# Centring expert 0's first weights instead of the tokens, in a fused gated transformer block on 8 cores

**Trace summary.** How to read it: one execution, slowest core, us unless ns; L and a number is a source line. 1 busy time by engine, 2 the same in 40 slices (tenths; PEclk the granted TensorE clock), 3 DMA queues, 4 the chain that set the end, 5 groups by cost and what they waited for, 6 DMA issues and landing times.

```text
span 55.5 us, 1243 instructions; the slowest of 8 cores (54.8 to 55.5 us)
## 1 busy us (share of the span) xinstructions
PE 49.6 (89%) x431; PEld 39.9 (72%) x431; DVE 28.1 (51%) x102; ACT 21.6 (39%) x60; POOL 19.4 (35%) x69
## 2 busy tenths in 40 slices
PE   2999999998999979998899399889999999999930
PEld 0448767887897958655485295369999899999910
DVE  2032358387917569402407872544864766448630
ACT  4402030199543525454344923717431421430400
POOL 5773737996003682784030002130357100000000
DMA  0496899999999999998300000000000000000001
GB/s 0 98 133 179 241 295 313 326 316 292 293 297 332 305 302 297 320 234 245 89 9 0 0 0 0 0 0 0 0 0 6 0 12 0 0 0 0 0 0 47
DMA packets 5638, 6.91 MB, mean 124 GB/s; under 512 B 672, under 2 KB 3872, under 8 KB 5632
## 3 DMA queue, kind: packets, MB, share of 16 engines
q1 hardware_dynamic: 5632, 6.84, 43.8%
HBM read 6.77 MB, written 0.07 MB: 123 GB/s over the span
## 4 chain that ended last, share of the span: by engine, by line
PE 73%; DVE 10%; ACT 6%; issue 3%; POOL 2%; DVEq 0%; ACTq 0%
PE ps L692 16%; PE ps L707 11%; PE ps L414 5%; PE ps L404 4%; PE ps L650 4%; PE ps L666 3%; ACT square L743 3%; PE ps L498 2%; DVE mx L881 2%; PE ps L527 2%; POOL rstd L290 2%; PE ps L551 2%; PE ps L425 2%; PE ps L531 2%; ACT gT L752 2%
## 5 line engine op out<-in xcount | busy, mean ns | idle before, releaser
L692 PE MATMUL ps<-XT,ew 128*128 128x128 f32 x76 | 9.8, 277 | 0.0
L692 PEld LDWEIGHTS ps<-XT,ew 128*128 128x128 f32 x76 | 9.0, 192 | 0.1
L290 POOL TENSOR_TENSOR rstd<-sumsq,neghalf 128x1 f32<-128x1 f32 x6 | 3.3, 552 | 11.4 <-ACT square L743 11.4
L707 PE MATMUL ps<-ew,am 128*128 128x128 f32 (+1 forms) x48 | 6.7, 280 | 0.0
L707 PEld LDWEIGHTS ps<-ew,am 128*128 128x128 f32 (+1 forms) x48 | 6.0, 191 | 0.3 <-issue 0.2
L414 PE MATMUL ps<-zeros 128*128 128x512 bf16 x14 | 5.0, 487 | 1.0 <-DVE zeros L856 1.0
L1010 DVE TENSOR_TENSOR am<-ps,sg 128x384 f32<-128x384 f32 x4 | 2.2, 558 | 3.2 <-PE ps L692 2.5
L1001 DVE SCALAR_TENSOR_TENSOR X<-ps,wexp,X 128x128 f32<-128x128 f32 x8 | 2.8, 345 | 1.4 <-POOL wexp L399 0.8
L414 PEld LDWEIGHTS ps<-zeros 128*128 128x128 bf16 x14 | 1.5, 116 | 2.6 <-issue 1.1
L854 DVE TENSOR_TENSOR YN<-ps,rstd 128x128 f32<-128x128 f32 x3 | 0.9, 292 | 4.5 <-POOL rstd L290 4.5
L809 ACT ACTIVATE sg<-ps 128x256 f32<-128x256 f32 x4 | 1.5, 384 | 3.5 <-PE ps L692 2.0
(11 more groups left out here) (237 smaller groups left out, 109.3 us busy)
## 6 DMA issues: line engine op xcount, KB each, us to landing
ew<-in_w SPq DMA_DIRECT2D x4, 384.0 KB, 8.8
ew<-in_w SPq DMA_DIRECT2D x4, 320.0 KB, 8.3
ew<-in_w SPq DMA_DIRECT2D x8, 128.0 KB, 6.0
mlp<-in_mlp SPq DMA_DIRECT2D x1, 521.0 KB, 6.8
dense_wt<-in_dense SPq DMA_DIRECT2D x1, 512.0 KB, 8.4
qw<-in_qw SPq DMA_DIRECT2D x1, 384.0 KB, 5.3
ew<-in_w SPq DMA_DIRECT2D x8, 48.0 KB, 7.5
late<-in_late SPq DMA_DIRECT2D x1, 273.0 KB, 7.9
```

Of the source, the lines that this page charges most:

```text
L290: return g.tensor_tensor(power(name)[0], src, exponent[:], ALU.pow)
L692: last = pe.matmul(dst, ew1[:, e // 2, at:at + 128], XT[:], start=True, stop=True)
L707: last = pe.matmul(ps[:, B_OE + e % 2, 0:D], am[0:kn_, e % 2, j, :], ew2[0:kn_, e, j, :], start=(i == 0), stop=(i == NCHUNK - 1))
```

**Old kernel.**

| | us |
|---|---|
| time, median of 3 runs | 57.33 |
| the profiled execution's own time | 57.22 |
| its span, first to last instruction, slowest core (core 2) | 55.5 |
| spans of the 8 cores | 54.8 to 55.5 |
| TensorE busy in the span | 49.6 (89%) |
| VectorE / ScalarE / GpSimd busy | 28.1 / 21.6 / 19.4 |
| last dense product ends, by the chain | 33.78 |
| x4 (X) written by VectorE | 34.93 to 35.28 |
| normalised x4 transposed, from PE's start (37.49) to ScalarE's copy (37.80) | 0.31 |
| expert 1's hidden product starts (L692) | 38.41 |
| wexp complete on GpSimd (L399, 42.98 for 0.26) | 43.24 |

**Computes.**

```python
x = x + tanh(g_xattn[0]) * L0_xattn(layernorm(x), ctx)            # x: 16 x 64 x 128
x = x + tanh(g_ffn[0])   * L0_ffn(layernorm(x))                   # three quantized + LoRA blocks
x = x + tanh(g_xattn[1]) * L1_xattn(layernorm(x), ctx, ctx, mask) # its last step: out = att @ dense_w + dense_b; layernorm(out) * g + b
x = x + tanh(g_ffn[1])   * L1_ffn(layernorm(x))

def L1_ffn(x):                            # 8 experts, top 2, 128 -> 2 x 352 -> 128
    logits = x @ gate_w.T
    top_w, top_i = top_k(softmax(logits), 2);  top_w /= sum(top_w)
    for e in range(8):
        h = x @ w1[e]
        oe = (silu(h[:, :352]) * h[:, 352:]) @ w2[e]
        out += sum(where(top_i == e, top_w, 0)) * oe
    return out
```

**Change tried.** Expert 0's first weights (two halves of 384 columns) are multiplied by the centring matrix on TensorE, one half before the dense product and one behind it, and copied by ScalarE to `w1c`. The raw x4 is then only transposed, and ScalarE instead of VectorE copies it. Sums, bias and Square of x4 go; its moments come from `bn_stats` and `bn_aggr` on VectorE. `max` and `max_index` read the logits from PSUM, `max` ahead of expert 0's activation, and the difference of the two maxima moves to GpSimd, as do some constants. The zero matmuls ahead of x4 go from 6 to 3, those ahead of the first transpose (`X1_TAIL`, 128 columns each) from 3 to 1; two memsets and one constant matrix go.

```diff
-IDLE = dict(x1=6, q1T_sb=1, x4=6, x4T=1)
-X1_TAIL = 3
+IDLE = dict(x1=6, q1T_sb=1, x4=3, x4T=1)
+X1_TAIL = 1
...
+B_W1C = (1, 3)
+GATE0 = NCHUNK * 128
...
-            g.memset(center_diag[:, 2:3], -1.0 / D)
-            g.memset(eps_x4[:], float(np.sqrt(MOE_EPS / D)))
...
-            g.affine_select(mean_diag[:], center_diag[:, 2:3].to_broadcast([128, D]), [[-1, D]], ALU.is_equal, 0.0, base=0, channel_multiplier=1
-                            ).then_inc(M["mean_set"], 1)
+            g.tensor_scalar(half_gate[:, 0:1], tg[:, 3:4], 0.5, 1.0, ALU.mult, ALU.mult)
+            g.tensor_scalar(half_gate[:, 1:2], tg[:, 3:4], -0.5, 1.0, ALU.mult, ALU.mult)
...
+            pool.wait_ge(M["top"], 1)
+            g.tensor_tensor(dl[:], top[:, 0:1], top[:, 1:2], ALU.subtract).then_inc(M["dlog"], 1)
+            pool.wait_ge(M["dlog"], 1)
...
-            g.tensor_scalar(tw[:, 0:1], th[:], 0.5, 0.5, ALU.mult, ALU.add)
-            link(g.tensor_scalar(tw[:, 1:2], th[:], -0.5, 0.5, ALU.mult, ALU.add))
-            link(g.tensor_scalar(tw[:], tw[:], tg[:, 3:4], 1.0, ALU.mult, ALU.mult))
+            g.tensor_scalar(tw[:, 0:1], th[:], half_gate[:, 0:1], half_gate[:, 0:1], ALU.mult, ALU.add)
+            link(g.tensor_scalar(tw[:, 1:2], th[:], half_gate[:, 1:2], half_gate[:, 0:1], ALU.mult, ALU.add))
...
+            def centered_w1(u):
+                pe.matmul(ps[:, B_W1C[u], 0:GATE0], center[:], ew1[:, 0, GATE0 * u:GATE0 * u + GATE0], start=True, stop=True).then_inc(F["w1c"], 1)
+
+            pe.wait_ge(ld_w1[0], 16)
+            centered_w1(0)
             pe.wait_ge(M["dense_w_sb"], 1)
...
-            keep_clock(B_Q1, "x4")
+            centered_w1(1)
+            keep_clock(B_R4, "x4")
 
             pe.wait_ge(M["x4s"], 1)
-            pe.matmul(bank(B_X4C), X[:], ident[:], start=True, stop=False)
-            pe.wait_ge(M["mean_set"], 1)
-            pe.wait_ge(M["x4_sum"], 1)
-            pe.matmul(bank(B_X4C), x4_sum[:].to_broadcast([TOK, D]), mean_diag[:], start=False, stop=True).then_inc(F["x4c"], 1)
+            transpose(bank(B_X4C), X[:]).then_inc(F["x4c"], 1)
             keep_clock(B_R4, "x4T")
+            pe.wait_ge(M["w1c_sb"], 2)
             pe.wait_ge(M["x4c_sb"], 1)
...
-                    last = pe.matmul(ps[:, u, TOK * j:TOK * j + TOK], ew1[:, 0, D * (NCHUNK * u + j):D * (NCHUNK * u + j) + D], XC[:], start=True, stop=True)
+                    last = pe.matmul(ps[:, u, TOK * j:TOK * j + TOK], w1c[:, D * (NCHUNK * u + j):D * (NCHUNK * u + j) + D], XC[:], start=True, stop=True)
...
+            def w1_copy(u):
+                act.wait_ge(F["w1c"], u + 1)
+                a.copy(w1c[:, GATE0 * u:GATE0 * u + GATE0], ps[:, B_W1C[u], 0:GATE0]).then_inc(M["w1c_sb"], 1)
+
+            w1_copy(0)
             act.wait_ge(F["dense"], 1)
             sum_squares("dense", bank(B_DENSE), eps_dense[:])
-            a.activation(x4_sum[:], xd_sum[:], ACT.Identity, bias=xb_sum[:], scale=r_dense).then_inc(M["x4_sum"], 1)
-            a.activation(x4_bias[:], x4_sum[:], ACT.Identity, bias=eps_x4[:], scale=-MEAN_SCALE).then_inc(M["x4_bias"], 1)
-            sum_squares("x4", X[:], x4_bias[:])
+            w1_copy(1)
+            act.wait_ge(F["x4c"], 1)
+            a.copy(XC[:], bank(B_X4C)).then_inc(M["x4c_sb"], 1)
...
-            v.tensor_reduce(xb_sum[:], XB[:], axis=AX.X, op=ALU.add)
...
-            v.tensor_reduce(xd_sum[:], XD[:], axis=AX.X, op=ALU.add).then_inc(M["xd_sum"], 1)
...
-            link(v.tensor_scalar(x4_mean[:], x4_sum[:], 1.0 / D, None, ALU.mult))
-            dve.wait_ge(F["x4c"], 1)
-            v.tensor_copy(XC[:], bank(B_X4C)).then_inc(M["x4c_sb"], 1)
-            r_x4, n_x4 = power("x4")
-            dve.wait_ge(M["ln_power"], n_x4)
-            v.tensor_scalar(XN[:], X[:], x4_mean[:], r_x4, ALU.subtract, ALU.mult).then_inc(M["x4"], 1)
+            dve.wait_ge(M["x4s"], 1)
+            stats("x4", X[:])
+            normalize("x4", XN[:], X[:]).then_inc(M["x4"], 1)
...
+            dve.wait_ge(F["gate"], 1)
+            v.max(top[:], bank(B_GATE, E)).then_inc(M["top"], 1)
             activate(0)
+            dve.wait_ge(M["top"], 1)
+            v.max_index(topi[:], top[:], bank(B_GATE, E)).then_inc(M["topi"], 1)
             lent(0)
-
-            dve.wait_ge(F["gate"], 1)
-            link(v.tensor_copy(lg[:], bank(B_GATE, E)))
-            link(v.max(top[:], lg[:]))
-            v.tensor_tensor(dl[:], top[:, 0:1], top[:, 1:2], ALU.subtract).then_inc(M["dlog"], 1)
-            v.max_index(topi[:], top[:], lg[:]).then_inc(M["topi"], 1)
```

More of the change, by code:

```diff
@@ L63 @@
                        ("gate", E), ("lg_rows", D), ("lb_rows", D))
[L67 to L71, removed]
+STATS = ["x1", "k1", "v1", "x2", "x4"]
+SUMSQ = ["y0", "y1", "y2", "q1", "dense"]
+LN_EPS = {"x1": 1e-5, "k1": 1e-6, "v1": 1e-6, "x2": 1e-5, "x4": 1e-5}
+FFN_EPS, LA_EPS = 1e-5, 1e-6
 POWERS = ["x1", "k1", "v1", "x2_std", "x2", "y0", "y1", "y2", "q1", "dense", "x4"]
-IDLE = dict(x1=6, q1T_sb=1, x4=6, x4T=1)
-X1_TAIL = 3
+IDLE = dict(x1=6, q1T_sb=1, x4=3, x4T=1)
+X1_TAIL = 1
 B_SC, B_ST = (0, 1, 2, 3), (4, 5, 6, 7)
@@ L142, in flamingo @@
         one = sb("one", [128, 1])
-        center_diag = sb("center_diag", [128, 3])
-        mean_diag = sb("mean_diag", [128, D])
+        center_diag = sb("center_diag", [128, 2])
         neghalf = sb("neghalf", [128, 1])
@@ L153, in flamingo @@
         eps_dense = sb("eps_dense", [128, 1])
-        eps_x4 = sb("eps_x4", [128, 1])
         dummy = sb("act_dummy", [1, 4])
@@ L199, in flamingo @@
         XD = sb("XD", [TOK, D])
[L200 to L204, removed]
+        w1c = sb("w1c", [D, 2 * GATE0])
         XC = sb("XC", [D, TOK])
@@ L213, in flamingo @@
         scaled_eps = sb("scaled_eps", [TOK, 1])
-        lg = sb("lg", [TOK, E])
         top = sb("top", [TOK, 8])
@@ L220, in flamingo @@
         tw = sb("tw", [TOK, 2])
+        half_gate = sb("half_gate", [TOK, 2])
         oh = sb("oh", [TOK, 2, E])
@@ L234, in flamingo @@
             "x1T", "k", "q", "v", "scores", "mxT", "k1v1", "shifted", "lora", "heads", "fold", "headsT", "late2", "dense_w", "up", "w0cc", "rx", "down", "prod", "x2T",
-            "y", "odd", "kv", "x2nT", "yT", "q1", "q1T", "norm", "att", "dense", "x4c", "r4", "x4T", "gate", "h", "oe")}
+            "y", "odd", "kv", "x2nT", "yT", "q1", "q1T", "norm", "att", "w1c", "dense", "x4c", "r4", "x4T", "gate", "h", "oe")}
         M = {n: sem(n) for n in (
@@ L239, in flamingo @@
             "up_sb", "x2", "x2T_sb", "x2n", "y0s", "h_sb", "resT_sb", "yn", "gT_sb", "scaled_eps", "q1n", "q1T_sb", "knvn", "kp_sb",
-            "kvx_sb", "slot_norm", "att_sb", "dense_w_sb", "xb", "xd", "xd_sum", "x4_sum", "x4_bias", "x4s", "x4c_sb", "r4_sb", "gR_sb", "sgR_sb", "mean_set", "gated_gb", "x4", "x4T_sb", "dlog", "topi", "wexp", "tanh_gate", "silu", "act_sb", "oe_read",
+            "kvx_sb", "slot_norm", "att_sb", "dense_w_sb", "xb", "xd", "x4s", "w1c_sb", "x4c_sb", "r4_sb", "gR_sb", "sgR_sb", "gated_gb", "x4", "x4T_sb", "top", "dlog", "topi", "wexp", "tanh_gate", "silu", "act_sb", "oe_read",
             "ln_var", "ln_sumsq", "ln_power", "lent_sb")}
@@ L387, in _ @@
             g.tensor_tensor(sgR[LAST:128, :], sg[LAST:128, 0, 2], R4[LAST:128, :], ALU.mult).then_inc(M["sgR_sb"], 1)
+            pool.wait_ge(M["sgR_sb"], 1)
             pool.wait_ge(M["topi"], 1)
-            link(g.tensor_copy(topf[:], topi[:]))
+            g.tensor_copy(topf[:], topi[:])
             pool.wait_ge(M["tanh_gate"], 1)
-            g.tensor_scalar(tw[:, 0:1], th[:], 0.5, 0.5, ALU.mult, ALU.add)
-            link(g.tensor_scalar(tw[:, 1:2], th[:], -0.5, 0.5, ALU.mult, ALU.add))
-            link(g.tensor_scalar(tw[:], tw[:], tg[:, 3:4], 1.0, ALU.mult, ALU.mult))
+            g.tensor_scalar(tw[:, 0:1], th[:], half_gate[:, 0:1], half_gate[:, 0:1], ALU.mult, ALU.add)
+            link(g.tensor_scalar(tw[:, 1:2], th[:], half_gate[:, 1:2], half_gate[:, 0:1], ALU.mult, ALU.add))
             for s in range(2):
@@ L651, in _ @@
             last.then_inc(F["dense"], 1)
-            keep_clock(B_Q1, "x4")
+            centered_w1(1)
+            keep_clock(B_R4, "x4")
             pe.wait_ge(M["x4s"], 1)
-            pe.matmul(bank(B_X4C), X[:], ident[:], start=True, stop=False)
-            pe.wait_ge(M["mean_set"], 1)
-            pe.wait_ge(M["x4_sum"], 1)
-            pe.matmul(bank(B_X4C), x4_sum[:].to_broadcast([TOK, D]), mean_diag[:], start=False, stop=True).then_inc(F["x4c"], 1)
+            transpose(bank(B_X4C), X[:]).then_inc(F["x4c"], 1)
             keep_clock(B_R4, "x4T")
+            pe.wait_ge(M["w1c_sb"], 2)
             pe.wait_ge(M["x4c_sb"], 1)
-            pe.wait_ge(ld_w1[0], 16)
             def begin(u, chunks):
                 for j in chunks:
-                    last = pe.matmul(ps[:, u, TOK * j:TOK * j + TOK], ew1[:, 0, D * (NCHUNK * u + j):D * (NCHUNK * u + j) + D], XC[:], start=True, stop=True)
```

(31 more changed lines are left out.)

**Effect.** Change in run time: -1.2%.

| | before | after |
|---|---|---|
| median of 4 runs, us | 57.34 | 56.45 |
| lowest to highest | 56.97 to 57.38 | 56.37 to 56.62 |
| ratio of the times | | 0.9877 (95% interval 0.9846 to 0.9907) |
| spans of the 8 cores in the profiled execution | 54.8 to 55.5 | 53.9 to 54.8 |

The ratio is 0.71 us of 57.34 (0.53 to 0.88); the two medians alone are 0.89 us apart.

A forecast was written before the change was run, and what follows sets the result against it. Short steps on several engines set the end around x4, TensorE almost without a gap from 36.5 us on. Gains of 0.3, 0.3 and 0.1 us: 57.33 - 0.7 = 56.65 us, range 56.2 to 57.15.

The forecast's parts named there:

- 0.3 us around x4: Around x4: 1/std comes some 0.3 us earlier by statistics instructions and the products behind it follow; gain 0.3 us.
- 0.3 us among the experts: Among the experts: earlier maxima and a shorter GpSimd chain bring weights over 1 us earlier; most of 0.4 us goes, gain 0.3.
- 0.1 us at the start: Kernel start: two fewer zero matmuls in the tail give 0.1 to 0.2 us; gain counted 0.1 us.
- A step inside that term: Around x4: with a bare transpose, expert 0 starts about 0.5 us earlier, more than can be used.
- X is written at 35.28 us in both kernels: Ahead of x4's transpose: X is written at an unchanged time, as its own inputs do not change.
- The copy was forecast 0.31 us behind TensorE's start: At x4's transpose: the copy can start 0.31 us after TensorE does, at 35.64 us.
- The normalisation, forecast for 36.68 us: Around x4: statistics from 35.31 us plus 1.37 us give the normalisation at 36.68 us, against 36.92 before.
- The centring products cost nothing: Around the dense product: 0.64 us each; the first fits TensorE's 0.84 us wait, the second replaces three fills; no cost.
- The step that failed: Kernel start: the tail of zeros ends at 5.12 us in the chain, but XN is ready at 4.63.
- The way to a slower kernel: First centring product delays the dense product; ScalarE's second-half copy and max_index eat the shorter chain's gain: 57.5 us; slower, chance 0.05.

**Why the prediction was right, and which of its terms were mis-sized.**

The forecast was 56.65 us, as a sum of 0.3 us around x4, 0.3 us among the experts and 0.1 us at the start (57.33 less 0.7 is 56.63, which it rounded). Measured were 56.45 us and a ratio of 0.9877, that is 0.71 us. Two causes of 0.40 and 0.32 us make it up, both shown by runs; that the medians are 0.89 us apart is not accounted for beyond them. That the sum fits is in part luck: it had 0.1 us too little among the experts and 0.1 us at the start that the kernel's time doesn't show.

**The main cause, 0.40 us: the experts' weights come over a microsecond earlier, and TensorE no longer waits for banks that VectorE has yet to read.** Before, the weights were complete at 43.24 us; VectorE had stood 0.75 us for them, and two groups of expert matmuls behind took 2.41 us instead of 2.01. The first waited for the bank that the late addition of expert 0 reads, the second for 32 lent rows that VectorE reads behind the additions. With the router's part alone in the old kernel (maxima from PSUM ahead of expert 0's activation, difference and halved gates on GpSimd), the stretch from expert 1 to the end fell from 14.97 to 14.58 us on cores 0 to 3; with that part alone taken out of the new kernel it was 14.97 on all eight, and the kernel took 56.78 us. The prediction read the right rows (0.91 us for six records worth 0.67, and another 0.16 behind) but counted on only 0.3 of the 0.4. The term was mis-sized, low by 0.1 us: the whole gap went. The 1.12 us by which the weights came earlier is 0.32 from the earlier start and 0.8 from the router; only the 0.8 counts here, since the gap moved unchanged when everything started 0.3 us earlier without the router's part. Which piece of the router's part matters most was not tried; the halving beforehand is little of it, as the gates' steps on GpSimd span 0.72 us before and 0.66 after.

**The second cause, 0.32 us: two paths around x4 were shortened together.** The prediction said that a bare transpose would let expert 0 start 0.5 us earlier, more than can be used, and that the statistics instructions bring 1/std 0.3 us earlier. 1/std did come 0.32 us earlier (36.56 us for 36.88) and all behind it followed. The runs show why neither could do it alone. With the statistics alone in the old kernel, 1/std lay ready for 0.5 us behind expert 0's first records, and 0.07 us was gained. With the centred weights but the old variance, TensorE stood 0.24 us before 1/std, and 0.03 us was gained. Together they gain 0.32 us.

**A step inside that term missed: expert 0 began 0.30 us earlier (36.20 for 36.50) and not 0.5.** Three pieces make the difference. "X is written at 35.28 us in both kernels" was wrong: in the four kernels that kept the row sum, X starts 0.58 to 0.59 us after GpSimd begins the power; in the three without it, 0.69, as in the changed kernel three waits stand in a row ahead of X (more on this below). The copy was forecast 0.31 us behind TensorE's start on the transpose and came 0.36 behind it, at 35.78 us instead of 35.64. And TensorE started on expert 0 0.42 us after the copy's start, for 0.35 before. So the four records end at 36.64 beside 1/std at 36.56: what was to be slack is the limit by a hair. It did not hurt the sum. The normalisation, forecast for 36.68 us, came at 36.67 by two errors that cancel: the statistics began 0.09 us later (35.40 for 35.31) and led to it in 1.27 us instead of 1.37.

**The centring products cost nothing, as forecast, but the first had no room to spare.** From the start of the normaliser's products (L639 before, L634 after) to the dense product's start it is 1.40 us in both kernels (30.35 to 31.75, 30.33 to 31.73). The prediction counted six records of 0.11 us, 0.64 together; the product was two records of 384 columns and took 0.84 us in the chain of waits, until 31.72, just the wait of 0.84 us that TensorE had there before.

**The start term, 0.1 us for a shorter tail of zeros, holds on some cores only and is not seen in the kernel's time.** The transpose of the row maxima started at 9.22 us on the mean of 32 cores in four traces with three zeros, and at 9.18 on that of 24 cores in three traces with one; single cores scatter from 8.67 to 9.86. The step that failed took one core's row, where the tail ended 0.5 us after the normalised tokens were ready, for all cores; even there their transpose began 0.28 us after them (4.91 us for 4.63). Where VectorE's statistics started before 3.0 us, the transpose of the normalised tokens did begin sooner with one zero, 0.17 us after the normalisation for 0.30; where the tokens landed later, it began 0.14 us after it with three zeros and with one. The rest goes with when the tokens land (2.65 to 3.36 us) and when TensorE leaves its lower level. In the old kernel's profile cores 1 and 2 got their tokens alike (2.89 and 2.91 us) and reached the row maxima at 8.90 and 9.70 us; a product of two records behind the first transpose took 0.22 us of the chain on the one and 0.43 on the other. And at 256 columns one and the same record of two executions took 0.42 us on core 0 of the one and 0.27 us on core 0 of the other. The Trainium skill, in TensorE: Matmul & The Clock Gate, Part 1 on the clock gate, says that the number of slow matmuls at a kernel's start varies from run to run; these records, 0.42 us and 0.27 us, agree. And the kernel's time is that of the slowest core, which reached the row maxima at 9.70 us in both profiles.

**The way to a slower kernel that the prediction named did not come about.** It was that the first centring product would delay the dense product, and that copies queued on ScalarE and `max_index` on VectorE would eat the gain. The dense product was not delayed. ScalarE's copy of the second half ran from 34.43 to 34.91 us, before X was even written, and `max_index` ended at 39.37, before the activation of expert 1's rows had its input.

**What to carry to other kernels.**

When two paths meet at one instruction within a tenth of a microsecond, shortening either alone brings next to nothing (0.07 and 0.03 us here, 0.32 together): work out both ends first, and judge the pair. A result that comes long before the end can still set a bank free late; look in the chain for groups of the busy engine that take longer than their equals (0.91 us beside 0.67), as a busy share of 89% hides them. And a saving read at the start of one core's trace has to be looked for on all of them, since landings and clock differ from core to core.

**What the runs showed of the hardware.**

The more waits stand in a row ahead of a VectorE instruction, the later it starts on a value from GpSimd, even when all but the last wait are already fulfilled. On all eight cores of the seven traces, with the power's wait alone the next VectorE instruction started 0.02 to 0.04 us after the power's end, whether VectorE had been busy (X in the kernel before, 34.93 us for 34.89) or idle, for up to 2.6 us. With one other wait in front, as ahead of the normalisations that follow the statistics, it was 0.10 to 0.12 us; with two in front, as ahead of X in the changed kernel, 0.14 to 0.15 us (35.01 for 34.87). The row sums that were taken out had stood between the waits for their inputs and the wait for the power; without it the three stand together, so removing an instruction that was hidden in a wait made the one behind it 0.1 us later. TensorE shows the same where a wait for the centred weights was put ahead of that for the copy of the tokens: it started 0.15 us after the end of a VectorE copy (35.85 us for 35.70) instead of 0.06 (36.50 for 36.44). That the waits are the cause is read from these rows; no run moved a wait alone.

`max` over 8 logits took 0.17 us read from PSUM, as it did from SBUF before, so the copy in front of it (0.17 us) made it no faster.

The row of the granted clock reads full from the start, though in the first three microseconds the matmuls of 512 zero columns follow each other at 0.43 us, which is the level of 1.2 GHz. There the records tell the level and that row doesn't.
